# Hybrid layer on eight cores: the last stage planned in a new unit order, and the FFN's inner sum moved from TensorE to VectorE

**Trace summary.** The page is one execution under the profiler, slowest core; times in us unless marked ns, Lnnn a source line. Parts: engine busy times, 40 slices in busy tenths (PEclk is TensorE's granted clock), DMA queues, the critical chain, the costliest instruction groups (busy, mean ns, idle before and its releaser), DMA issues.

```text
span 2664.4 us, 54649 instructions; the slowest of 8 cores (2651.8 to 2664.4 us)
## 1 busy us (share of the span) xinstructions
PE 2216.4 (83%) x21607; PEld 1362.6 (51%) x21866; DVE 1241.7 (47%) x2588; ACT 1491.7 (56%) x1929; POOL 497.6 (19%) x457
## 2 busy tenths in 40 slices
PE   4788788898899986788988999898987888988853
PEld 2355456566666654445554646464554444545421
DVE  3166666555555544432232332323222455766665
ACT  2232223222222222368888889787887878888720
POOL 0000000000000000010010000100000447678776
PEclk9999899999999998999999999999998989999975
DMA  9034343311111122200000000000003202212221
GB/s 292 32 80 111 86 107 84 82 56 56 56 56 56 40 87 82 70 19 8 17 23 6 22 6 18 11 18 9 8 6 106 72 25 89 87 62 84 86 81 48
DMA packets 62296, 156.12 MB, mean 59 GB/s; under 512 B 7969, under 2 KB 24353, under 8 KB 61538
## 3 DMA queue, kind: packets, MB, share of 16 engines
q1 hardware_dynamic: 59184, 143.68, 15.9%
q0 software_dynamic: 1024, 8.39, 2.4%
q10 hardware_dynamic: 1842, 0.54, 0.1%
HBM read 110.64 MB, written 58.72 MB: 64 GB/s over the span
## 4 chain that ended last, share of the span: by engine, by line
PE 62%; DVE 16%; ACT 7%; issue 6%; POOL 6%; DMA 2%; another core or an unknown queue 1%; ACTq 0%; POOLq 0%; DVEq 0%; SPq 0%
PE SB L1081 9%; PE F L1027 9%; PE AVB L1109 8%; PE AV L978 7%; PE SA L959 7%; PE F L1055 5%; ACT attB L1655 4%; DVE bnst L1157 3%; PE F L935 3%; POOL ff L826 3%; PE F L1067 3%; PE F L921 2%; PE F L1009 1%; PE F L879 1%; POOL ytB L832 1%
## 5 line engine op out<-in xcount | busy, mean ns | idle before, releaser
L1655 ACT ACTIVATE attB<-SB,negCB 128x1024 bf16<-128x1024 f32 (+3 forms) x1152 | 1153.3, 1045 | 232.1 <-PE SB L1081 180.0
L1109 PEld LDWEIGHTS AVB<-VB,attB 128*128 128x128 bf16 x8448 | 380.0, 98 | 212.1 <-issue 88.4
L1081 PE MATMUL SB<-Q,K 64*128 64x512 bf16 (+3 forms) x2304 | 434.9, 373 | 62.4 <-ACT attB L1655 61.4
L1109 PE MATMUL AVB<-VB,attB 128*128 128x65 bf16 x8448 | 455.1, 195 | 16.7 <-DVE ctxn L1468 12.2
L1617 ACT ACTIVATE attA<-SA,cst 128x256 bf16<-128x256 f32 x272 | 124.9, 467 | 343.6 <-PE SA L959 339.7
L1027 PE MATMUL F<-BT,wrB 128*128 128x512 bf16 x923 | 264.7, 384 | 23.1 <-DVE K L1407 6.8
L959 PE MATMUL SA<-qbA,XT 128*128 128x256 bf16 (+1 forms) x2176 | 276.0, 272 | 5.0 <-ACT attA L1617 4.9
L978 PE MATMUL AV<-Va,attA 128*128 128x512 bf16 x983 | 270.1, 397 | 4.7 <-issue 1.1
L1261 DVE TENSOR_TENSOR asum<-asum,attA 128x256 f32<-128x256 f32 (+1 forms) x256 | 106.7, 417 | 329.0 <-ACT attA L1617 326.0
L959 PEld LDWEIGHTS SA<-qbA,XT 128*128 128x128 bf16 x2176 | 210.5, 99 | 84.1 <-issue 11.3
L807 POOL TENSOR_SCALAR_AFFINE_SELECT attB<-attB 128x256 bf16<-128x256 bf16 x160 | 65.6, 410 | 767.9 <-ACT attB L1655 767.9
(11 more groups left out here) (167 smaller groups left out, 2518.8 us busy)
## 6 DMA issues: line engine op xcount, KB each, us to landing
xp<-x SPq DMA_DIRECT2D x64, 512.0 KB, 5.3
xs<-xp SPq DMA_DIRECT2D x32, 512.0 KB, 3.3
xtB<-xs SPq DMA_DIRECT2D x32, 512.0 KB, 8.0
out<-xtB SPq DMA_DIRECT2D x32, 512.0 KB, 3.5
b_scr<-lntA SPq DMA_DIRECT2D x32, 256.0 KB, 2.4
btin<-b_scr SPq DMA_DIRECT2D x32, 256.0 KB, 6.4
c_scr<-ctxT SPq DMA_DIRECT2D x64, 128.0 KB, 1.9
CTX<-c_scr SPq DMA_DIRECT2D x8, 1024.0 KB, 5.8
```

The lines of the kernel that those rows point to most:

```text
L1081: mm = e.matmul(M.SB[g % 2][:, h, qo:512], M.K[p % NR][64 * h:64 * h + 64, kc * 128:(kc + 1) * 128], M.Q[p % NR][64 * h:64 * h + 64, q0 + ...
L1109: mm = e.matmul(M.AVB[:, h, 66 * t:66 * t + 65], M.attB[:, g % 3, h, t * 128:(t + 1) * 128], M.VB[p % NR][:, kc, h, 0:65], start=(n == 0 a ...
L1655: q.on(e.activation(M.attB[:, g % 3, :, qo:512], M.SB[g % 2][:, :, qo:512], AF.Exp, bias=M.negCB[:, 8 * p + i:8 * p + i + 1])).then_inc(P. ...
```

**Old kernel.**

- time, median of 3 runs: 2668.73 us
- the profiled execution's own time: 2665.97 us
- its span, slowest core (all cores): 2664.4 us (2651.8 to 2664.4)
- PE busy: 2216.4 us (83%)
- ACT busy: 1491.7 us (56%)
- DVE busy: 1241.7 us (47%)
- POOL busy: 497.6 us (19%)

**Reference program.**

```python
x = x + attn_a(layernorm(x))     # one head of width 1024, causal
x = x + ffn(layernorm(x))
x = x + attn_b(layernorm(x))     # 16 heads of 64, causal; output projection, residual, layernorm
x = x + ffn(layernorm(x))

def ffn(x):                      # M = 64, INNER = 16
    s = einsum('btd,dm->btm', x, Win) + bin_
    h = relu(s[..., None] * W1 + b1)
    g = einsum('btmh,mh->btm', h, W2) + b2
    return einsum('btm,md->btd', g, Wout) + bout
```

**Modification.** The FFN no longer folds its inner sum by a matmul: VectorE adds the two accumulators and then adds the two partition halves with the constant, straight into the operand of the output matmul. In stage B's FFN the hidden products also go from GpSimd to VectorE. The early units now end after chunk 5 of pair 4 (38 units in place of 40); the remaining 26 follow a fixed list, and the chunk order of the last stage follows from it. The projections of pair 7 are held back until pair 4. Early diagonal steps are still masked by GpSimd, late ones by small matmuls.

```diff
-HEAD = 5
-ORDER = [0, 2, 3, 1, 6, 5, 7, 4]
-UNITS = ([(p, i) for p in range(HEAD) for i in range(NQ2)]
-         + [(p, i) for i in ORDER for p in range(HEAD, NP)])
+HEADS = [(p, i) for p in range(4) for i in range(NQ2)] + [(4, i) for i in range(6)]
+LATE = [(6, 0), (6, 1), (7, 1), (7, 0), (5, 1), (5, 0), (4, 7), (5, 4), (6, 4), (7, 4),
+        (5, 2), (6, 2), (6, 3), (7, 2), (5, 3), (7, 3), (5, 7), (6, 7), (4, 6), (7, 7),
+        (5, 5), (6, 5), (7, 5), (5, 6), (6, 6), (7, 6)]
+LATE_AT = {i: n for n, (p, i) in enumerate(LATE)}
+ORDER = sorted(range(NQ2), key=lambda i: LATE_AT[i])
+UNITS = HEADS + LATE
...
# the planner's costs
     DVE = {"op": 0.75,
            "ostat": 1.6, "onorm": 0.85, "Fstat": 3.1, "Faff": 0.85, "Ftr": 0.7, "Fproj": 0.45,
-           "Fmid": 0.5, "Fstack": 0.45, "Fout": 0.7, "ctr": 0.45, "bfin": 1.3}
+           "Fmid": 1.95, "Fsum": 1.0, "Fout": 0.7, "ctr": 0.45, "bfin": 1.3}
-    POOL = {"ostat": 2.4, "onorm": 4.8, "Fhid": 0.7}
+    POOL = {"ostat": 2.4, "onorm": 4.8}
...
# stage B's FFN in the last stage
-        for j in range(8):
-            mid += [one(0.0, "Fhid", "B", u, j)]
-            mid += [one(0.0, "Fmid", "B", u, j - 1)] if j else []
-        mid += [one(0.0, "Fmid", "B", u, 7)]
-        mid += [sliced(2, 0.45, "Fstack", "B", u)]
+        mid += [one(0.0, "Fmid", "B", u, j) for j in range(0, 8, 2)]
+        mid += [one(0.0, "Fsum", "B", u)]
...
# filler of the early units
-    ahead = Filler(plan, [z for p in range(1, NP) for z in proj_pieces(p)]
-                   + [one(0.0, "oload")])
+    ahead = Filler(plan, [z for p in range(1, NP - 1) for z in proj_pieces(p)])
+    last_pair = Filler(plan, proj_pieces(NP - 1) + [one(0.0, "oload")])
+    both = ahead.total + last_pair.total
...
-        ahead.run(ahead.total * acc / total + (1.3 if n == 0 else 0.0))
+        quota = both * acc / total + (1.3 if n == 0 else 0.0)
+        ahead.run(quota)
+        if p >= NP - NR:
+            last_pair.run(quota - ahead.done)
...
# GpSimd
-        elif kind == "Fhid":
...
-            q.on(e.tensor_scalar(M.ff[:, 1 + j % 2, :], M.ff[:, 0, :], M.w1p[:, j:j + 1],
-                                 M.nb1p[:, j:j + 1], ALU.mult, ALU.max)).then_inc(P.g_h, 1)
...
# TensorE
-        elif kind == "Fstack":
...
-            mm = e.matmul(M.F[b][0:64, 0:QA], M.stack2, M.ff[:, 3 + s, :], start=(s == 0),
-                          stop=(s == 1))
...
         elif kind == "Fout":
             ph, u, t, oh = a
             bk = bank(it)
-            out_of_bank(("Fstack", ph, u))
+            q.wait_ge(P.d_ga, ffn_nth(ph, u) + 1)
...
# VectorE: the Fmid of stage B that took GpSimd's products is gone, and that of stage A serves both
-        elif kind == "Fstack" and a[2] == 1:
-            ph, u = a[:2]
-            if u > 0 or ph == "B":
+        elif kind == "Fsum":
+            ph, u = a
+            n = ffn_nth(ph, u) + 1
+            q.wait_ge(P.d_g, 8 * n)
+            q.on(e.tensor_tensor(M.ff[:, 3, :], M.ff[:, 3, :], M.ff[:, 4, :], ALU.add)
+                 ).then_inc(P.d_gs, 1)
+            if n > 1:
                 b, use = tb.bank[("Fout",) + ((ph, u - 1) if u else ("A", NQA - 1)) + (1, 1)]
                 q.wait_ge(P.f_mm[b], use)
             own(("fprep",))
-            bk, freed = in_bank(it[:-1])
-            q.on(e.tensor_scalar(M.g_aug[0:64, :], bk[0:64, 0:QA], M.gcon[0:64, :], None,
-                                 ALU.add)).then_inc(freed, 1)
+            q.wait_ge(P.d_gs, n)
+            q.on(e.scalar_tensor_tensor(M.g_aug[0:64, :], M.ff[0:64, 3, :], M.gcon[0:64, :],
+                                        M.ff[64:128, 3, :], ALU.add, ALU.add)
+                 ).then_inc(P.d_ga, 1)
...
+def ffn_nth(ph, u):
+    return u + (NQA if ph == "B" else 0)
```

More of the change, by code:

```diff
@@ L84, in ffn_pieces @@
     out += [one(0.0, "Fmid", ph, u, j) for j in range(0, 8, 2)]
-    out += [sliced(2, 0.45, "Fstack", ph, u)]
+    out += [one(0.0, "Fsum", ph, u)]
     out += [one(0.25, "Fout", ph, u, t, oh) for t in range(2) for oh in range(2)]
@@ L231 @@
     PE = {"op": 0.22, "Ftr": 0.13,
-          "Fproj": 0.23, "Fstack": 0.45, "Fout": 0.25, "ctr": 0.25}
+          "Fproj": 0.23, "Fout": 0.25, "ctr": 0.25}
     DVE = {"op": 0.75,
            "ostat": 1.6, "onorm": 0.85, "Fstat": 3.1, "Faff": 0.85, "Ftr": 0.7, "Fproj": 0.45,
-           "Fmid": 0.5, "Fstack": 0.45, "Fout": 0.7, "ctr": 0.45, "bfin": 1.3}
+           "Fmid": 1.95, "Fsum": 1.0, "Fout": 0.7, "ctr": 0.45, "bfin": 1.3}
     ACT = {"orst": 0.6, "Frst": 0.6}
-    POOL = {"ostat": 2.4, "onorm": 4.8, "Fhid": 0.7}
+    POOL = {"ostat": 2.4, "onorm": 4.8}
     LAG = {"cload": 5.0, "pload": 8.0}
@@ L255, in needs @@
         if k == "cload":
-            return [("ctr", UNIT[p, ORDER[a[0]]]) for p in range(HEAD, NP)]
+            return [("ctr", UNIT[p, ORDER[a[0]]]) for p in range(NP)]
         if k == "op":
@@ L276, in needs @@
             return ([("Ftr",) + a[:2] + (t,) for t in range(2)]
-                    + ([("Fmid", a[0], a[1] - 1, 7)] if a[1] else []))
-        if k == "Fhid":
-            return [("Fproj",) + a[:2]] + ([("Fmid",) + a[:2] + (a[2] - 2,)] if a[2] > 1 else [])
+                    + ([("Fmid", a[0], a[1] - 1, 6)] if a[1] else []))
         if k == "Fmid":
-            return [("Fhid",) + a]
-        if k == "Fstack":
-            return [("Fmid",) + a[:2] + (7,)]
+            return [("Fproj",) + a[:2]]
         if k in ("Fout", "Fstore"):
-            return [("Fstack",) + a[:2]]
+            return [("Fsum",) + a[:2]]
         if k == "pload" and a[0] >= 2:
@@ L338, in put @@
                 self.pool = max(self.pool, t) + self.POOL[k]
-                if k != "ostat":
+                if k == "onorm":
                     t = self.pool
@@ L467, in plan_b @@
     cost = [0.21 + 2 * (512 - first_query(g)) * 0.000833 for g in range(len(STEPS))]
-    half = FIRST[HEAD * NQ2]
+    half = FIRST[len(HEADS)]
     total = sum(cost[:half])
@@ L475, in plan_b @@
             ahead.rest()
+            last_pair.rest()
         put(("bS", g + 2))
         acc += cost[g]
-        before = ahead.done
-        ahead.run(ahead.total * acc / total + (1.3 if n == 0 else 0.0))
+        before = ahead.done + last_pair.done
+        quota = both * acc / total + (1.3 if n == 0 else 0.0)
+        ahead.run(quota)
+        if p >= NP - NR:
+            last_pair.run(quota - ahead.done)
         put(("bAV", g))
-        clock += max(cost[g], 0.66 * (512 - first_query(g)) / 512.0 + ahead.done - before)
+        clock += max(cost[g], 0.66 * (512 - first_query(g)) / 512.0
+                     + ahead.done + last_pair.done - before)
         if n == cnt - 1:
@@ L491, in plan_b @@
     ctrs = st.lanes[0]
-    for x in range(HEAD * NQ2):
+    for x in range(len(HEADS)):
         st.done["bfin", x] = 0.0
+        if ("ctr", x) not in [z for _, z in later]:
+            st.done["ctr", x] = 0.0
     for g in (half, half + 1):
@@ L512, in plan_b @@
     st.rest()
-SLICES = {"Ttr": 4, "Ftr": 4, "Fproj": 4, "Fstack": 2, "q": 4, "v": 8, "btr": 4, "kq": 8,
+SLICES = {"Ttr": 4, "Ftr": 4, "Fproj": 4, "q": 4, "v": 8, "btr": 4, "kq": 8,
           "bv": 4, "op": 8}
@@ L740, in sync_program @@
             m = a[0]
-            for p in range(HEAD, NP):
+            for p in range(NP):
                 n = nth["ctr", UNIT[p, ORDER[m]]] - 1
@@ L803, in gpsimd_program @@
             j = STEPS[g][4]
-            if j < 4 and g < FIRST[HEAD * NQ2]:
+            if j < 4 and g < FIRST[len(HEADS)]:
                 at = M.attB[:, g % 3, :, 128 * j:128 * j + 128]
@@ L1002, in tensor_program @@
                 mm.then_inc(P.f_mm[b], 1)
-        elif kind == "Fstack":
[L1004 to L1008, removed]
-            mm = e.matmul(M.F[b][0:64, 0:QA], M.stack2, M.ff[:, 3 + s, :], start=(s == 0),
-                          stop=(s == 1))
-            if s == 1:
-                mm.then_inc(P.f_mm[b], 1)
         elif kind == "Fout":
@@ L1083, in tensor_program @@
                               M.Q[p % NR][64 * h:64 * h + 64, q0 + qo:q0 + 512], start=True,
-                              stop=(n >= 4 or p < HEAD), tile_position=(64 * h, 0),
+                              stop=(n >= 4 or x < len(HEADS)), tile_position=(64 * h, 0),
                               skip_group_check=True)
-            if n < 4 and p >= HEAD:
+            if n < 4 and x >= len(HEADS):
                 q.wait_ge(P.d_tri, 2)
@@ L1098, in tensor_program @@
             x, p, i, kc, n, cnt = STEPS[g]
-            if n < 4 and p < HEAD:
+            if n < 4 and x < len(HEADS):
                 q.wait_ge(P.g_bmask, masked(g))
@@ L1299, in vector_program @@
                  ).then_inc(freed, 1)
[L1300 to L1314, removed]
         elif kind == "Fmid":
             ph, u, jj = a
-            n = 8 * u + jj
+            n = 8 * ffn_nth(ph, u) + jj
             if jj == 0:
@@ L1320, in vector_program @@
                 q.wait_ge(P.d_gp, 2)
-                if u > 0:
```

(7 more changed lines are left out.)

**Estimate beforehand.** TensorE was taken to bound the first stage, ScalarE and TensorE the second's attention, then a serial chain over one row chunk at a time: 2668.7 - 20 - 36 - 4 = about 2608 us, 2572 to 2640 in 8 of 10 cases.

**Outcome.** About level: a run takes 0.3% less time than it did.

The kernel takes 2661.53 us against 2668.71 us: a ratio of 0.997, interval [0.9962, 0.9978], so the gain of 7 us is clear of noise. The forecast was 2608 us, a gain of 61 us.

The account below looks back on a forecast made before the run.

Parts of the forecast that it names:

- Stage A: First stage: two pairs of fp32 matmul records per FFN unit vanish; sixteen units at 1.27 us, about 20 us less.
- mostly moves: First stage: the removed matmuls' wait for VectorE mostly goes to the output matmul; VectorE adds about half a microsecond per unit.
- Tail: From 2560 us to the end, 104 us: only one row chunk should be left in the new order, 36 us less.
- a single chunk of 68 us: Tail: the one chunk left, from projection through both FFN units, put at about 68 us.
- VectorE's products at 0.41 us: Tail: eight hidden products of 1.32 us on GpSimd become 0.41 us ones on VectorE.
- Attention of the late units: Second stage: 20 us of TensorE work comes in, 20 us of fp32 matmuls go, masks cost 3; net about 4 less.
- moving TensorE work but not adding any: Second stage's attention: projections packed into two units fewer shift TensorE work without increasing it.
- still fits: Late units: VectorE, busy 132 of 200 us, can take on 16 times about 3.7 us.
- The strongest way to slower: VectorE's products delay softmax divisions, 2 us at each of 26 late units; denser projections cost 50 us early; near 2710 us.

**Why the prediction was wrong.**

The kernel was to gain 61 us and gained 7. The main cause lies in the first stage (A): taking the fp32 fold off TensorE also moved VectorE's instructions in its queue, so that TensorE waited longer and ran at a lower clock, and the stage took 7.0 us more on the core read here (core 4) in place of 20 us less. With VectorE's old order kept, the same sum gave 2626.7 us in place of 2661.5. The tail gave half of what was forecast.

**Stage A, the main cause.** The forecast said that the fp32 fold of 16 units would vanish for 20 us, its wait would mostly move to the output matmul, and VectorE's sums would cost little. There the stage grew from 1147.5 to 1154.5 us instead. The step that failed is the wait that "mostly moves": it took the order of VectorE's queue as given. The planner spreads filler by booked TensorE time; with the fold's 0.9 us no longer booked, a unit's last four inner products were issued one attention step later, behind a row sum that waits for ScalarE. TensorE's wait before the output matmul rose to 43.5 us, against 22.0 us before the fold and 6.7 us behind it. From 160 to 1115 us TensorE had a mean granted clock of 0.92 in place of 0.95, a mix of 1.2 and 2.4 GHz: worked out from these means, some 150 of 955 us at 1.2 GHz in place of 95. Behind one such wait, of 4.09 us, the granted clock was 0.53 for the next 10 us, after 1.00 ahead of it. The Trainium skill (TensorE: Matmul & The Clock Gate, section HAM oscillation) describes the same: gaps in TensorE's work put its clock back to half rate; this trace agrees. So the other matmuls took back what the fold had freed: over the stage TensorE was busy 945 us both before and after, and idle 7 us more.

Two runs show it. With the fold back on TensorE in stage A alone, the wait was 22.0 us again, stage B began at 1145.9 us and the kernel took 2652.5 us. With the sum kept on VectorE, the fold's time still booked, the products so put back into their old places and the sum right behind them, the wait was 21.8 us, the clock 0.94, stage B began at 1119.7 us, and the kernel took 2626.7 us, 1.4% under the kernel before (0.9858 [0.984, 0.9876]). So the 20 us were there to be had: in that run stage A was 27.8 us shorter than in the kernel before, with TensorE busy 17.3 us less (927.6 against 944.9) and idle 10.5 us less. Against the changed kernel it was 34.8 us shorter, half of it idle time (17.4 us) and half matmul time (17.4 us): the waits were paid once as waits and once more as slower matmuls.

**Tail.** The work behind the last exponential, the rest of two row chunks, was to become a single chunk of 68 us, a figure put without a sum: 36 us less. It fell by 18.8, from 114.2 to 95.4 us. The direction was right, the size of that term was not: the last chunk took 82.9 us from its projection to the end, 14.9 more than the 68. Two things bear on it. The plan still left three FFN units behind the last attention step, the last chunk's two and one of the chunk ahead of it, so that the last chunk's projection began 12.5 us after the last exponential and shared its first 13 us with the other chunk's output matmuls. And VectorE's products at 0.41 us were read from a stage where GpSimd is idle. Beside GpSimd's elementwise work of 2.3 to 2.8 us an instruction, the first four of the last chunk's first unit took 8.4 us in place of 1.3. Cutting four GpSimd instructions to 64 columns, which leaves out their other columns' work, shortened the tail by 7.3 us in a single execution; that shows the second reason for half of the 14.9 us. The first is read from the trace, and no run says how much of the other half it explains.

**Attention of the late units.** The forecast was 4 us less, the trace says 2 us less, but not by the sum given, so that the closeness is luck. The parts were taken as additive: fewer fp32 matmuls, denser projections that meant "moving TensorE work but not adding any", VectorE's load that "still fits". Alone, the new order cost 28 us (2694.0 us, attention 34.7 us longer on core 4), and the new FFN of the last stage alone cost 30 us (2696.9 us, attention 20.0 us longer and tail 10.5 us longer). Together, with stage A untouched, they gained 14 us (2652.5 against 2666.2). With the order alone the early units, with the same projections beside fewer steps, were 26 us of exponentials behind by 1960 us. With the FFN alone, TensorE waited 36.8 us for the softmax divisions from 2000 to 2550 us, against 26.2 before: the way to slower that the forecast named (divisions queued behind the products), with 10.6 us of extra waiting in place of the 52 us that it put there. Why the late stretch makes up the debt only with both parts, 409 us of exponentials in 470 us against 375 to 387, is not settled; a plan made for both together, or VectorE's work spread over 492 steps in place of 432, could each do it, and no run separates them.

**The strongest way to slower**, 2 us of TensorE's time at each late unit and 50 us in the early ones, did not come in the kernel as changed: there TensorE waited 21.0 us for the divisions from 2000 to 2550 us, less than the 26.2 before. Its other half began as said, with 29 us less of exponentials in the early units by 1960 us (642 against 671), and the late units made that up.

**What to carry to other kernels.**

Where a planner spreads work by booked cost, removing an instruction moves everything behind it: after taking a cost out, compare the order of each engine's queue with that of before, above all where an in-order engine has a short dependent chain between instructions that wait for another engine. Parts of a change that share one plan are not worth the sum of their single values: here each alone cost 1% and both gained. A duration read where a neighbouring engine is idle need not hold where it is busy: 0.41 us became up to 2.5 us here.

**What the runs showed of the hardware.**

- VectorE's fp32 tensor_scalar from SBUF to SBUF was held for whole GpSimd instructions: median 408 ns, maximum 2505 ns, where GpSimd's 128x1024 products take 2.3 to 2.8 us; with GpSimd short they took 0.3 to 0.4 us each. The Trainium skill (GPSIMD Engine Reference, section Key points) says that GpSimd shares its SBUF interfaces with VectorE and contends with instructions in a two-port mode or with two SBUF inputs; the trace agrees for a two-input one, the last sum of one unit, which took 2.44 us in place of 0.48 beside a GpSimd sum. The tensor_scalar has one SBUF input, and whether it ran in a two-port mode no run shows; it was held all the same, and the price was up to a whole GpSimd instruction.
- Instructions that read PSUM were not held. From 2000 to 2560 us of the changed kernel, the FFN's residual sums out of PSUM averaged 0.68 us both beside GpSimd and alone, while the hidden products averaged 1.69 us against 0.40 (worked out from the two engines' instructions on core 4). Nor was bn_stats held, which reads SBUF alone: 0.68 us both ways.
